# A two-stage conditioned residual kernel: x of half the tiles transposed in 32x32 squares on VectorE, with new chunks, banks and orders

## The chip, the cores and the metric

One core of one Trainium2 chip. The metric is the time of one execution on the device in microseconds; lower is better.

## The reference

`x` is (64, 64, 256) float32: 64 batches of S = 64 tokens with D = 256 features; `cond_512` is (64, 128). All is float32.

```
# first stage: each batch has its own scales from cond @ gamma and offsets from cond @ beta
w_down = down_project * (cond @ down_gamma) + cond @ down_beta     # per batch, (256, 64)
act    = relu(x @ w_down)                                          # (B, S, 64)
w_up   = up_project * (cond @ up_gamma) + cond @ up_beta           # per batch, (64, 256)
x      = x + (act @ w_up + x)
# second stage
styles = cond @ (affine_w / sqrt(128)).T + affine_b
dcoefs = rsqrt(sum((weight * styles) ** 2, axis=2) + 1e-8)
y      = clip((x * styles) @ weight.T * dcoefs + bias, -256, 256)
out    = x + y
```

## The kernel before

The 4096 tokens are cut into 8 tiles of T = 512 (8 batches). Inside, the features lie on the 128 partitions, in two chunks (c = 0, 1: features 0 to 127 and 128 to 255), and tokens on the free axis, so every tile is transposed on the way in and out.

The beta terms make rank-one parts: x @ (down * g + b) is g times (x @ down) plus b times the sum of x over the features. So each tile has a product and a sum. For one tile:
- `transpose_in` (line 677): 8 transposes of 128x128 on TensorE from `x_nat` into `ps_io`; ScalarE copies them to `hT` (`evacuate_x`, line 240). Tile 0 goes in two halves (`transpose_first`, `evacuate_first`).
- `pair_x` (GpSimd, 575): the two chunks of hT added.
- `down_project` (701): TensorE, the two halves of the tile's tokens side by side on 64 columns each. `down_sum` (714): the paired x against ones.
- VectorE multiplies both with tables and adds (`scale_down`, `sum_down`), ScalarE makes the rounded ReLU (`relu_high`), VectorE its remainder (`relu_low`): an fp32r high and a low part.
- `up` (722): five fp32r products, two for each chunk and one for the sum of act, which ScalarE copies to `act_sum` (`evacuate_sum`).
- VectorE scales and adds `hT` (`scale_up`, `add_up`); GpSimd makes the offset product and sum (`offset_scale`, `offset_add`) and multiplies by the styles (`modulate`), giving `xm`. For tile 4 the offset product is on VectorE.
- `linear(t, o)` (735): the 256x256 weight in fp32, for output chunk o.
- Demodulation, bias, clip and residual add: ScalarE with scale and bias for each batch (8 instructions of 64 columns a chunk), or VectorE in two instructions (`demodulate`, `clip_low`, chunk 1 of tiles 1, 3, 4, 5, 6), then VectorE's `finish` into `z`.
- `transpose_out` (690): 8 transposes into `ps_io`; ScalarE copies to `out_nat` (`evacuate_out`), SP stores.

The last tile runs in two halves (`end_...`), so that the end is short. One matrix product of fp32 stands in the trace as two records.

Tables are computed once: `down_tables`, `up_tables`, `styles`, `norms` with a Newton step for the root. They need cond transposed, `affine_w` transposed (`transpose_affine`) and the weight transposed (`transpose_weight`).

The order on each engine is written out by hand at the end of each engine's block, and the engines meet in semaphores. An instruction that waits holds all behind it on its engine. PSUM: `ps_io` (two banks) is shared by transposes in and out, `ps_down` holds down product and sum of one tile (tile 1 borrows a bank of `ps_y`), `ps_sum` the sum of act, `ps_up` and `ps_y` two banks each.

SP's queue issues x tile 0 in four parts, `down_project`, x 1, the tables, the weight and x 2 to 7 (lines 186 to 197), then the stores. ScalarE's queue loads cond, the down tables and the vectors. Eight products of 64 columns of ones run ahead of the first transposes (line 819).

## Time and profile before

| | |
|---|---|
| median of 2 runs | 83.65 us (83.61 to 83.69) |
| profiled execution | 82.34 us |
| its span, first to last instruction | 80.5 us |
| TensorE busy, share | 72.5 us, 90% |
| VectorE, ScalarE, GpSimd | 75%, 67%, 73% |
| granted TensorE clock, mean | 0.994 |
| read from HBM, written | 5.15 MB, 4.19 MB |

The page gives each engine's busy time and 40 slices of it, the chain of waits that ended last and the costliest groups. In the rows, PE is a TensorE product, PEld its weight load, DVE is VectorE, ACT ScalarE, POOL GpSimd and SPq the SyncE queue. L743 is line 743 of the kernel. A row of groups ends with the busy time, the mean of one in ns, and the idle time before them.

### The profile page before, as it was taken

The numbers are of one execution on the slowest core, as the hardware profiler recorded it, in microseconds if no ns is written. First come the engines' busy times: TensorE is split into PE (matmuls) and PEld (weight loads), VectorE is DVE, ScalarE is ACT, GpSimd is POOL, SyncE is SP. The second block draws the span as 40 slices with busy tenths as digits, with TensorE's granted clock in tenths as the row PEclk, the third lists the DMA queues.
The fourth block names the chain that finished last, engine by engine and source line by source line (L and its number), as shares of the span: only waits on it lengthen the run. The fifth ranks groups of instructions, "written<-read, shape, count | busy, mean of one in ns | idle before, by whom it ended". The sixth has DMA issues, their size and how long they took to land.

```text
span 80.5 us, 1252 instructions
## 1 busy us (share of the span) xinstructions
PE 72.5 (90%) x388; PEld 45.6 (57%) x388; DVE 60.0 (75%) x104; ACT 53.8 (67%) x131; POOL 58.8 (73%) x41
## 2 busy tenths in 40 slices
PE   5956995998989999999999999999999999999820
PEld 5624683776866535843664465647448465587600
DVE  1000179099799789899799969998999989989830
ACT  0362670695695579983957999469889496198740
POOL 3005460099989999999999999999799999990000
PEclk9999999999999999999999999999999999999997
DMA  1979799996000000000000000734240520701895
GB/s 24 261 224 309 226 289 286 368 349 220 7 0 0 0 0 4 0 0 8 4 0 0 0 0 22 238 122 139 94 166 0 193 80 0 260 0 59 267 312 144
DMA packets 10734, 9.42 MB, mean 117 GB/s; under 512 B 1060, under 2 KB 10728, under 8 KB 10728
## 3 DMA queue, kind: packets, MB, share of 16 engines
q1 hardware_dynamic: 10352, 9.24, 36.2%
q10 hardware_dynamic: 376, 0.10, 0.5%
q8 instruction: 3, 0.05, 0.2%
q14 instruction: 3, 0.02, 0.1%
HBM read 5.15 MB, written 4.19 MB: 116 GB/s over the span
## 4 chain that ended last, share of the span: by engine, by line
PE 76%; DMA 8%; SPq 7%; ACT 2%; DVE 2%; issue 2%
PE ps_y L743 26%; DMA x_nat<-in_x_dram 8%; PE ps_io L697 8%; PE ps_io L686 8%; PE ps_down L711 8%; PE ps_up L731 6%; PE ps_up L732 5%; PE ps_down L718 4%; PE ps_sum L733 2%; PE ps_y L754 2%; PE ps_up L754 2%; PE ps_sum L743 2%; PE ps_down L743 2%; SPq L187 2%; SPq L191 1%
## 5 line engine op out<-in xcount | busy, mean ns | idle before, releaser
L261 ACT ACTIVATE ps_y<-ps_y,vec_cols,demod 128x64 f32<-128x64 f32 x64 | 19.4, 400 | 4.9 <-PE ps_y L743 4.9
L743 PE MATMUL ps_y<-xm,wT 128*128 128x512 f32 x48 | 21.7, 592 | 0.0
L580 POOL TENSOR_TENSOR x_pair<-hT 128x512 f32<-128x512 f32 x8 | 10.2, 1273 | 10.6 <-ACT hT L236 5.4
L595 POOL TENSOR_TENSOR hT<-hT,off_sc 128x1024 f32<-128x1024 f32 x7 | 16.5, 2362 | 0.2
L743 PEld LDWEIGHTS ps_y<-xm,wT 128*128 128x128 f32 x48 | 9.0, 189 | 8.7 <-issue 8.1
L601 POOL TENSOR_TENSOR xm<-hT,style 128x1024 f32<-128x1024 f32 x7 | 13.3, 1903 | 0.3
L586 POOL TENSOR_TENSOR off_sc<-act_sum,up_tab 128x1024 f32<-128x1024 f32 x6 | 11.4, 1901 | 0.6 <-ACT act_sum L255 0.6
L392 DVE TENSOR_TENSOR ps_up<-ps_up,up_tab 128x1024 f32<-128x1024 f32 x8 | 9.8, 1228 | 2.6 <-PE ps_sum L733 2.5
L405 DVE TENSOR_TENSOR hT<-ps_up,hT 128x1024 f32<-128x1024 f32 x8 | 9.8, 1222 | 0.2
L242 ACT ACTIVATE hT<-ps_io 128x1024 f32<-128x1024 f32 x7 | 7.2, 1029 | 3.9 <-PE ps_io L686 3.9
L270 ACT ACTIVATE out_nat<-ps_io,shift 128x1024 f32<-128x1024 f32 (+1 forms) x9 | 8.1, 934 | 2.2 <-PE ps_io L697 1.9
L421 DVE SCALAR_TENSOR_TENSOR z<-ps_y,hT 128x512 f32<-128x512 f32 x12 | 8.2, 687 | 0.7 <-ACT ps_y L261 0.5
L686 PE MATMUL ps_io<-ident,x_nat 128*128 128x128 f32 x56 | 7.5, 277 | 1.3 <-DMA x_nat<-in_x_dram 0.9
L711 PE MATMUL ps_down<-hT,dp_sb 128*64 128x256 f32 x56 | 7.6, 392 | 0.7 <-ACT hT L236 0.7
L697 PEld LDWEIGHTS ps_io<-ident,z 128*128 128x128 f32 x56 | 6.3, 141 | 2.9 <-issue 2.8
L686 PEld LDWEIGHTS ps_io<-ident,x_nat 128*128 128x128 f32 x56 | 6.1, 141 | 3.3 <-issue 1.7
L697 PE MATMUL ps_io<-ident,z 128*128 128x128 f32 x56 | 7.4, 275 | 0.1
L731 PE MATMUL ps_up<-act_hl,up_hi 128*128 128x512 f32 x16 | 7.0, 440 | 0.2 <-DVE hT L405 0.2
L711 PEld LDWEIGHTS ps_down<-hT,dp_sb 128*64 128x64 f32 x56 | 3.4, 136 | 5.3 <-issue 3.4
L732 PE MATMUL ps_up<-act_hl,up_lo 128*128 128x512 f32 x16 | 6.3, 395 | 0.0
L471 DVE COPY down_tab<-ps_up 128x64 f32<-128x64 f32 x1 | 0.2, 225 | 7.1 <-PE ps_up L772 7.1
L255 ACT ACTIVATE act_sum<-ps_sum 128x512 f32<-128x512 f32 x7 | 4.2, 599 | 2.0 <-PE ps_sum L733 1.8
(105 smaller groups left out, 109.7 us busy)
## 6 DMA issues: line engine op xcount, KB each, us to landing
x_nat<-in_x_dram SPq DMA_DIRECT2D x7, 512.0 KB, 8.7
out_dram<-out_nat SPq DMA_DIRECT2D x5, 512.0 KB, 2.9
out_dram<-out_nat SPq DMA_DIRECT2D x4, 256.0 KB, 2.3
x_nat<-in_x_dram SPq DMA_DIRECT2D x4, 128.0 KB, 2.4
out_dram<-out_nat SPq DMA_DIRECT2D x4, 128.0 KB, 2.4
w_sb<-in_L_cond_weight_dram SPq DMA_DIRECT2D x1, 256.0 KB, 4.9
up_sb<-n_L_cond_up_project_dram SPq DMA_DIRECT2D x2, 64.0 KB, 4.2
aff_sb<-in_L_cond_affine_w_dram SPq DMA_DIRECT2D x1, 128.0 KB, 4.0
```

What stands on the lines that cost most here:

```text
L261: last = act.activation(tokens, tokens, ACT.Relu, bias=vec_cols[:, DC + c:DC + c + 1], scale=demod[:, c, t * TB + b:t * TB + b + 1])
L392: dve.tensor_tensor(by_batch(ps_up[:]), by_batch(ps_up[:]), per_batch(up_tab[:, 0, :, batches(t)]), ALU.mult).then_inc(up_scaled, 1)
L580: pool.tensor_tensor(x_pair[:, t % 2], hT[:, t, 0], hT[:, t, 1], ALU.add).then_inc(x_paired, 1)
L586: pool.tensor_tensor(by_batch(off_sc[:, t % 2]), sums, per_batch(up_tab[:, 1, :, batches(t)]), ALU.mult).then_inc(off_scaled, 1)
L595: pool.tensor_tensor(hT[:, t], hT[:, t], off_sc[:, t % 2], ALU.add).then_inc(x2_ready, 1)
L601: pool.tensor_tensor(by_batch(xm[:, t % 3]), by_batch(hT[:, t]), per_batch(style2[:, :, batches(t)]), ALU.mult).then_inc(xm_ready, 1)
L686: last = pe.transpose(ps_io[:, c * T + j * P:c * T + (j + 1) * P], x_nat[:, t, j, c * P:(c + 1) * P], ident[:])
L697: last = pe.transpose(ps_io[:, j * D + c * P:j * D + (c + 1) * P], z[:, t % 3, c, j * P:(j + 1) * P], ident[:])
L711: pe.matmul(down_bank(t)[half * H:(half + 1) * H, 0], dp_sb[:, c], hT[:, t, c, halves(half)], start=(c == 0), stop=(c == DC - 1))
L731: pe.matmul(ps_up[:, c], up_hi[:, c * P:(c + 1) * P], act_hl[:, t % 2], start=True, stop=False)
L732: pe.matmul(ps_up[:, c], up_lo[:, c * P:(c + 1) * P], act_hl[:, t % 2], start=False, stop=True)
L743: last = pe.matmul(y_bank(t, o), wT[:, c, o * P:(o + 1) * P], xm[:, t % 3, c], start=(c == 0), stop=(c == DC - 1))
```

## The change

x of tiles 0 to 3 is loaded so that 32 tokens lie on 32 partitions and each quarter of the features on a quarter of the partitions (four loads of 32 partitions a tile, runs of 64 features, 256 bytes). One VectorE instruction for each tile (`transpose_x`) transposes all 32x32 squares, straight into `hT`, with no PSUM and no copy. Then feature 2k + c lies on partition k, so chunks are the even and odd features everywhere (`chunk`): weights of `up`, `linear`, the tables, the transposes in of tiles 4 to 7 and the outputs of `transpose_out` in PSUM have a step of two elements. `down_project`'s weight is loaded to match, in runs of 512 bytes.

Down product and sum of tile t lie in bank t % 2 of `ps_d`, which the sum of act takes over after them; so `down_project(t)` waits for the copy of sum t - 2. Only tiles 2 to 5 have their chunks added on GpSimd; for 0, 1, 6 and 7 `down_sum` reads both chunks of hT, in twice the products. The warm-up is 5 + 2 + 3 fp32r products of 512 columns. No offset product is on VectorE. Demodulation is a VectorE multiply and a ScalarE ReLU with bias for five chunks (`clip_low` on ScalarE), the same on VectorE for one, all in ScalarE for the others. The last tile is stored in two halves of 256 KB instead of four quarters. x 2 is loaded ahead of `affine_w` and the weight, half of x 0 on ScalarE's queue. The orders of all engines are new.

```diff
+    SQ = 32
+    Q = P // SQ
+    F = T // SQ
-    DEMOD_ON_DVE = (1, 3, 4, 5, 6)
-    OFFSET_ON_DVE = (4,)
+    SQUARED = (0, 1, 2, 3)
+    THROUGH_PE = tuple(t for t in range(TILES) if t not in SQUARED)
+    PAIRED = (2, 3, 4, 5)
+    OFFSET_ON_DVE = ()
+    MULTIPLIED = ((1, 4, 6), (1, 3, 5))
+    x_squares = rows.rearrange("(t f r) (q e) -> t q r f e", r=SQ, q=Q, f=F)
+    def chunk(columns, c):
+        return columns.rearrange("p (k c) -> p k c", c=DC)[:, :, c]
...
-            return ps_y[:, 0].rearrange("p (g t) -> p g t", g=2) if t == 1 else ps_down[:]
+            return ps_d[:, t % 2].rearrange("p (g t) -> p g t", g=2)
+        def sum_bank(t):
+            return ps_d[:, t % 2]
+        def load_square(eng, t, q):
+            eng.dma_start(x_in[q * SQ:(q + 1) * SQ, t].rearrange("p (f e) -> p f e", f=F),
+                          x_squares[t][q]).then_inc(x_loaded[t], 16)
+            def load(t):
+                if t in SQUARED:
+                    for q in range(Q):
+                        load_square(sp, t, q)
+                else:
+                    sp.dma_start(x_in[:, t].rearrange("p (j d) -> p j d", j=TJ), x_tiles[t]).then_inc(x_loaded[t], 16)
+            load_square(sp, 0, 0)
+            load_square(sp, 0, 1)
+            sp.dma_start(dp_sb[:], down_project.rearrange("(p c) h -> p c h", c=DC)).then_inc(dp_in, 16)
+            load(1)
             for part in range(2):
                 sp.dma_start(up_sb[part * H:(part + 1) * H, :], up_project).then_inc(up_in, 16)
-            sp.dma_start(aff_sb[:], affine_w.rearrange("(c p) w -> p c w", p=P)).then_inc(aff_in, 16)
             sp.dma_start(ugb_sb[:, 0], up_gamma).then_inc(ugb_in, 16)
             sp.dma_start(ugb_sb[:, 1], up_beta).then_inc(ugb_in, 16)
+            load(2)
+            sp.dma_start(aff_sb[:], affine_w.rearrange("(c p) w -> p c w", p=P)).then_inc(aff_in, 16)
             sp.dma_start(w_sb[:], weight.rearrange("(o p) c -> p o c", p=P)).then_inc(w_in, 16)
-            for n in range(2, TILES):
-                sp.dma_start(x_nat[:, n], x_tiles[n]).then_inc(x_loaded[n], 16)
+            for t in range(3, TILES):
+                load(t)
...
-            def end_store(part, o):
-                blocks, cols = slice(part * TJ // 2, (part + 1) * TJ // 2), slice(o * P, (o + 1) * P)
-                sp.wait_ge(end_out[part * DC + o], 1)
-                sp.dma_start(out_tiles[LAST][:, blocks, cols], out_nat[:, LAST, blocks, cols]).then_inc(out_stored, 16)
+            def end_store(part):
+                blocks = slice(part * TJ // 2, (part + 1) * TJ // 2)
+                for o in range(DC):
+                    sp.wait_ge(end_out[part * DC + o], 1)
+                sp.dma_start(out_tiles[LAST][:, blocks], out_nat[:, LAST, blocks]).then_inc(out_stored, 16)
...
             act.dma_start(cond_sb[:], cond).then_inc(cond_in, 16)
+            load_square(act, 0, 2)
+            load_square(act, 0, 3)
...
+            def clip_low(t, c):
+                act.wait_ge(y_scaled[c], MULTIPLIED[c].index(t) + 1)
+                act.activation(y_bank(t, c), y_bank(t, c), ACT.Relu,
+                               bias=vec_cols[:, 1, c:c + 1]).then_inc(clipped(t, c)[0], 1)
...
+            def transpose_x(t):
+                dve.wait_ge(x_loaded[t], 16 * Q)
+                dve.transpose(hT[:, t].rearrange("p c t -> p (c t)"),
+                              x_in[:, t].rearrange("p (f s c) -> p c f s", c=DC, s=SQ)).then_inc(xT_squared, 1)
...
+            relu_high(7)
             evacuate_sum(6)
-            relu_high(7)
-            demodulate(4, 0)
+            demodulate(4, 1)
             evacuate_out(3)
+            clip_low(4, 0)
             evacuate_sum(7)
             demodulate(5, 0)
             evacuate_out(4)
-            demodulate(6, 0)
+            demodulate(6, 1)
+            clip_low(6, 0)
+            end_demodulate(0, 0)
             evacuate_out(5)
+            evacuate_end(0, 1)
+            end_clip_low(1, 1)
+            evacuate_out(6)
+            evacuate_end(1, 1)
+            evacuate_end(1, 0)
             evacuate_end(0, 0)
-            evacuate_out(6)
-            evacuate_end(0, 1)
-            evacuate_end(1, 0)
-            evacuate_end(1, 1)
         @block.vector
...
+            transpose_x(0)
             down_tables()
-            dve.wait_ge(dtab_sb, 1)
+            transpose_x(1)
             scale_down(0)
             sum_down(0)
-            up_tables()
+            transpose_x(2)
             relu_low(0)
             scale_down(1)
+            up_tables()
             sum_down(1)
-            dve.wait_ge(utab_sb, 1)
             scale_up(0)
+            add_up(0)
             relu_low(1)
-            add_up(0)
+            transpose_x(3)
+            add_eps()
             scale_down(2)
+            scale_up(1)
             sum_down(2)
-            scale_up(1)
+            add_up(1)
+            scale_down(3)
             relu_low(2)
...
             def down_sum(t):
-                pe.wait_ge(x_paired, t + 1)
-                for half in range(2):
-                    last = pe.matmul(down_bank(t)[half * H:(half + 1) * H, 1], ones[:], x_pair[:, t % 2, halves(half)],
-                                     start=True, stop=True)
+                if t in PAIRED:
+                    before = PAIRED.index(t)
+                    pe.wait_ge(x_paired, before + 1)
+                    for half in range(2):
+                        last = pe.matmul(down_bank(t)[half * H:(half + 1) * H, 1], ones[:],
+                                         x_pair[:, before % 2, halves(half)], start=True, stop=True)
+                else:
+                    for c in range(DC):
+                        for half in range(2):
+                            last = pe.matmul(down_bank(t)[half * H:(half + 1) * H, 1], ones[:],
+                                             hT[:, t, c, halves(half)], start=(c == 0), stop=(c == DC - 1))
                 last.then_inc(down_ps, 1)
...
+            warm_up(5)
+            transpose_cond()
+            warm_up(2)
+            down_tables()
+            warm_up(3)
             down_project(0)
-            down_tables()
-            transpose_in(1, 0)
             down_sum(0)
+            down_project(1)
             transpose_affine()
+            down_sum(1)
             up_tables()
-            down_project(1)
-            down_sum(1)
-            transpose_in(2, 0)
-            pe.wait_ge(dtab_sb, 1)
-            pe.wait_ge(affT_sb, 3)
-            pe.wait_ge(up_lo_ready, 1)
             up(0)
-            transpose_in(3, 0)
-            down_project(2)
-            down_sum(2)
             transpose_weight()
             styles()
+            down_project(2)
+            transpose_in(4)
+            down_sum(2)
+            norms()
             up(1)
-            transpose_in(4, 0)
-            norms()
-            transpose_in(5, 0)
+            transpose_in(5)
             down_project(3)
             down_sum(3)
+            transpose_in(6)
+            linear(0, 1)
             up(2)
-            pe.wait_ge(wT_sb, 1)
-            pe.wait_ge(style_sb, 1)
-            pe.wait_ge(ssq_ready, 1)
-            linear(0, 1)
-            pe.wait_ge(wT_sb, 1)
-            pe.wait_ge(newton, 4)
+            transpose_in(7)
+            down_project(4)
             linear(0, 0)
-            down_project(4)
             down_sum(4)
-            transpose_in(6, 0)
             up(3)
             linear(1, 1)
+            down_project(5)
+            transpose_out(0)
             linear(1, 0)
-            down_project(5)
-            transpose_in(7, 0)
             down_sum(5)
             up(4)
             linear(2, 1)
+            down_project(6)
             linear(2, 0)
-            down_project(6)
-            transpose_out(0, 8)
             down_sum(6)
+            transpose_out(1)
             up(5)
             linear(3, 1)
-            transpose_out(1, 8)
             linear(3, 0)
             down_project(7)
+            transpose_out(2)
             down_sum(7)
-            transpose_out(2, 8)
             up(6)
+            linear(4, 1)
             linear(4, 0)
-            linear(4, 1)
-            transpose_out(3, 8)
+            transpose_out(3)
             up(7)
+            linear(5, 1)
             linear(5, 0)
-            linear(5, 1)
-            transpose_out(4, 8)
+            transpose_out(4)
             linear(6, 1)
             linear(6, 0)
+            end_linear(0, 1)
             end_linear(0, 0)
-            transpose_out(5, 8)
-            end_linear(0, 1)
+            transpose_out(5)
+            end_transpose(0, 1)
+            end_linear(1, 0)
+            end_linear(1, 1)
+            transpose_out(6)
+            end_transpose(1, 1)
+            end_transpose(1, 0)
             end_transpose(0, 0)
-            end_linear(1, 0)
-            transpose_out(6, 8)
-            end_linear(1, 1)
-            end_transpose(0, 1)
```

## Rows read from the trace of the kernel before

**Rows 1.** The page: busy time of all engines; PE's 40 slices.

```profile
PE 72.5 (90%) x388; PEld 45.6 (57%) x388; DVE 60.0 (75%) x104; ACT 53.8 (67%) x131; POOL 58.8 (73%) x41
...
PE   5956995998989999999999999999999999999820
```

**Rows 2.** The chain of waits in order of time: start us, us, what.

```profile
6.87 6.76 DMA x_nat<-in_x_dram
...
13.68 1.09 PE ps_io L686 x8
14.77 0.23 PE ps_up L731
...
19.47 0.22 issue
...
22.00 1.03 ACT hT L242
...
30.47 1.01 PE ps_down L711 x8
31.49 0.43 PE ps_down L718 x4
...
47.59 0.43 PE ps_up L731
...
65.80 0.88 PE ps_io L697 x8
66.68 1.72 PE ps_sum L743 x4
...
74.94 0.88 PE ps_y L754 x4
...
77.80 0.47 ACT out_nat L276
```

**Rows 3.** Windows of 5 us: busy and count by engine, granted clock, DMA share, GB/s.

```profile
5.00:10.00 5.00, 3.58 (x32) 2.35 (x32) 0.28 (x2) 2.12 (x5) 2.00 (x2) 1.00 0.89 277
10.00:15.00 5.00, 4.14 (x33) 3.15 (x32) 3.60 (x9) 1.84 (x7) 1.26 (x1) 1.00 0.97 302
15.00:20.00 5.00, 4.75 (x35) 3.25 (x34) 3.87 (x6) 3.96 (x9) 4.02 (x3) 1.00 0.96 310
```

**Rows 4.** DMA queues, 3 to 4 us, ScalarE's queue: packets, MB, share of 16 engines.

```profile
q10 hardware_dynamic: 215, 0.05, 22.7%
```

**Rows 5.** DMA queues, 16 to 18 us, SP's queue.

```profile
q1 hardware_dynamic: 707, 0.70, 109.7%
```

**Rows 6.** Timeline of TensorE, 8 to 14 us: start us, us, instruction.

```profile
9.75 0.44 PE L780 MATMUL ps_up<-ident,aff_sb 128*128 128x128 f32 x2
...
10.27 1.10 PE L787 MATMUL ps_y<-condT,ugb_sb 128*128 128x64 f32 x8
```

**Rows 7.** Groups by line and shape: busy us, mean ns, idle before.

```profile
L261 ACT ACTIVATE ps_y<-ps_y,vec_cols,demod 128x64 f32<-128x64 f32 x64 | 19.4, 400 | 4.9 <-PE ps_y L743 4.9
...
L392 DVE TENSOR_TENSOR ps_up<-ps_up,up_tab 128x1024 f32<-128x1024 f32 x8 | 9.8, 1228 | 2.6 <-PE ps_sum L733 2.5
...
L270 ACT ACTIVATE out_nat<-ps_io,shift 128x1024 f32<-128x1024 f32 x5 | 5.6, 1115 | 1.4 <-PE ps_io L697 1.1
...
L731 PEld LDWEIGHTS ps_up<-act_hl,up_hi 128*128 128x128 f32 x16 | 3.0, 188 | 1.8 <-issue 1.5
...
L452 DVE RECIPROCAL dm_r<-ps_y 128x128 f32<-128x128 f32 x1 | 0.9, 948 | 0.0
...
L365 DVE MEMSET ones_r<- 128x128 f32 x1 | 0.2, 165 | 0.0
...
L362 DVE MEMSET ones<- 128x64 f32 x1 | 0.1, 112 | 0.8 <-PEq L916 0.8
```

**Rows 8.** Timeline of ScalarE near the end of the span.

```profile
74.98 1.26 ACT L270 ACTIVATE out_nat<-ps_io,shift 128x512 f32<-128x512 f32 x2 [0.84 <-PE ps_io L697]
```

**Rows 9.** DMA queues, 4.2 to 4.4 us, SP's queue.

```profile
q1 hardware_dynamic: 87, 0.03, 58.9%
```

More of the change, by code:

```diff
@@ new lines, in transpose_cond, with down_tables @@
+            def transpose_cond():
+                pe.wait_ge(ident_ready, 1)
+                pe.wait_ge(cond_in, 16)
+                pe.transpose(cond_ps, cond_sb[:], ident[0:B, 0:B]).then_inc(condT_ps, 1)
+            def down_tables():
+                pe.wait_ge(condT_sb, 1)
+                pe.wait_ge(dgb_in, 32)
+                for g in range(2):
+                    for half in range(2):
+                        mine = condT[:].rearrange("k (t h b) -> k h t b", h=2, b=HB)[:, half]
+                        last = pe.matmul(down_tab_ps[half * H:(half + 1) * H, g * TILES * HB:(g + 1) * TILES * HB],
+                                         dgb_sb[:, g], mine, start=True, stop=True)
+                last.then_inc(dtab_ps, 1)
@@ new lines, in transpose_affine, with up_tables @@
+            def transpose_affine():
+                pe.wait_ge(aff_in, 16)
+                pe.wait_ge(vec_in, 32)
+                for c in range(DC):
+                    pe.transpose(affine_ps[:, c * P:(c + 1) * P], aff_sb[:, c], ident[:])
+                for c in range(DC):
+                    last = pe.transpose(vec_ps[:, :, c], chunk(vec_rows[:], c), ident[0:2, 0:2])
+                last.then_inc(affT_ps, 1)
+            def up_tables():
+                pe.wait_ge(condT_sb, 1)
+                pe.wait_ge(ugb_in, 32)
+                for g in range(2):
+                    for c in range(DC):
+                        last = pe.matmul(up_tab_ps[:, (g * DC + c) * B:(g * DC + c + 1) * B],
+                                         chunk(ugb_sb[:, g], c), condT[:], start=True, stop=True)
+                last.then_inc(utab_ps, 1)
```

444 lines of the change are left out of this document (213 added, 231 removed).

## The prediction

> **What bounds the kernel now.** I read the page's busy shares and slices first: TensorE is busy 90% of the span, VectorE 75%, GpSimd 73%, ScalarE 67%, and PE's digits are nines from slice 13 to the last three [rows 1]. Then the chain of waits, in order of time. It has three parts [rows 2]. The head, 13.68 us, ends in 6.76 us of waiting for x of tile 2. The middle, from the transposes of tile 2 at 13.68 us to the last `end_linear` (over at 75.83 us), is TensorE alone, but for 22.00 to 23.03 us, which is a ScalarE copy under which the norms' products run, and two pieces of 0.22 us and less. The tail, 4.7 us, is one demodulation, clip, add, transpose, copy and store. So a gain must start the continuous stretch earlier, take TensorE work out of it, or shorten the tail. `up(0)` starts at 14.77 us; what TensorE still has to do from there is 61.06 us, of which 0.7 is idle (0.04, 0.22, about 0.37 after the norms, 0.07), so 60.4 us.
>
> The prices of that work, from the chain [rows 2]: eight transposes 0.88 us, or 1.09 with a fresh start; a `down_project` of 8 records 1.01; a `down_sum` over paired x of 4 records 0.43; the first product of `up` 0.23, or 0.43. Four records at 0.43 make eight at 0.86, so 1.01 holds a seam of 0.15. A seam of 0.15 to 0.20 us stands at every change between the 64-column products (down) and the 128-column ones.
>
> **The head after the change.** `up(0)` now waits, on TensorE's own queue, for `transpose_affine`, `down_sum(1)` and `up_tables`, which stand before it, and the load of `affine_w` is issued behind the twelve loads of x 0 to 2. So the first question is when `aff_sb` lands. Tiles 0 to 3 come in runs of 256 bytes, 2048 for a tile against 512 of 1 KB. The ScalarE queue's packets between 3 and 4 us are nearly all of 256 bytes: 22.7% of 16 engines for 1 us, over 215, is 17 ns each [rows 4]. A 1 KB packet is 109.7% of 2 us of 16 engines over 707, 50 ns [rows 5]. So four runs cost 68 ns where one cost 50, and a tile 2.2 us where it cost 1.6. Ahead of the end of `aff_sb` stand 6144 + 256 packets at 17 ns, 384 at 50 ns (`up`, `ugb`) and 448 of 512 bytes, which I put halfway at 33 ns: 143 us of engine time, 8.9 us over 16, and 9.5 us at the engines' mean share of 0.94 over 5 to 20 us [rows 3]. Packets start near 2 us, so `aff_sb` is there at about 11.9 us with its receipt. Then TensorE needs 0.6 for the affine transposes, 9.75 to 10.27 us with the small one [rows 6], 1.2 for `down_sum(1)`, now eight records with its seams, and 1.1 for `up_tables`: `up(0)` at 14.8 us.
>
> The other road is not later. By the same sum tile 2 is there at 11.4 us, VectorE's `transpose_x(2)` ends at 12.6 and `relu_low(0)` some 0.9 later. VectorE's queue now has `transpose_x(1)` ahead of `scale_down(0)` and `transpose_x(2)` ahead of `relu_low(0)`, so two loads hold everything behind them; with x 1 there at about 7.7 us the first doesn't bite. The square transposes have no row before. The nearest is the 128x1024 multiply, 1.23 us, which I take. From below, memsets of 64 and 128 columns at 112 and 165 ns make 0.9 us; from above, the slowest VectorE row, the reciprocal at 948 ns for 128 columns, would be 7.6 us for 1024 and put `up(0)` near 20 us [rows 7]. I keep both ends.
>
> So what is removed in the head, 24 transposes and three copies of ScalarE, was hidden behind the wait for x 2 anyway, and `up(0)` stays where it was: 14.77 against 14.8, **0.0 us**. The ten warm-up products (0.23 to 0.46 us each) lie before x 0 is transposed, at about 6 us, and cost nothing.
>
> **The middle.** Nothing but TensorE's sum counts while no other engine is late.
> - Tile 3 no longer passes through TensorE: -1.0 us. (Tiles 4 to 7 still do; 0 to 2 were before 14.77.)
> - Tiles 6 and 7 lose their pair additions, so `down_sum` reads both chunks, 8 records for 4: +0.43 twice, +0.9 us. For tiles 0 and 1 this falls before `up(0)` and is counted there.
> - The new order splits the down products more: from `up(0)` on there are 11 groups of them against 8, each with two seams. 6 seams at 0.16: +1.0 us.
> - The idle 0.7 us mostly goes: the norms stand before `up(1)` and two banks serve down and sum in turn. Walking the waits through with these durations, `up(1)` starts at 20.8 us, `down_project(3)` at 23, `up(2)` at 27.3, `up(3)` at 33 (32.95 before, but with tile 7 already transposed), and I find only 0.2 us of idling: -0.5 us. What is next behind is `relu_low(2)` on VectorE, 0.7 us ahead of `up(2)`.
>
> GpSimd gives away four pair additions (1.3 us each), ScalarE four copies; VectorE gets four transposes and loses four clips and an offset product. All three lie beside TensorE, so that relief is worth nothing by itself. Sum of the middle: -1.0 + 0.9 + 1.0 - 0.5 = **+0.4 us**.
>
> **Strides.** The even/odd chunks make weight reads 8 bytes apart, and `transpose_out` writes PSUM 8 bytes apart. No row has a strided one. The weights of `up` load in 188 ns under products that come every 233 [rows 2, 7]; under those of `linear`, every 429, a doubling stays hidden, for `up` it would cost 4 x 0.14 a tile, 4.6 us in all. For the writes, an `up` product writes 512 packed columns in 0.23 us, 0.9 ns for 8 bytes; a transpose of 128 columns takes 0.11 us, 0.85 ns a column, so one column in each 8 bytes is no faster than what PSUM takes already [rows 2]. I take 0, and twice the time (+0.88 us x 7) as the other end. The Trainium skill, "Advanced Engine Details and Errata", section "PSUM Cachelines", speaks against the change here: it says that any access that isn't contiguous slows products significantly. No row of this case has such a write; by that rule the time is the third rival's.
>
> **The tail.** The last two `end_linear` end one output transpose earlier (-0.9), but ScalarE now has in a row, from the end of `linear(5,0)`, 0.87 us before `linear(6,1)` starts: a demodulation of tile 5 (8 x 0.30), out 4 (1.1), a demodulation of tile 6 (2.45), a clip (0.6, as half of out 5), half of a demodulation (1.2), out 5 in two (1.3), an end copy and a clip (1.0), out 6 (1.3) and three end copies (1.5) [rows 7, 8]. That is 12.9 us and ends 12.0 us after `linear(6,1)` starts; before it ended 78.27 - 66.68 = 11.6 [rows 2]. The stores are two of 256 KB for four of 128, with the last landing in the same 2.3 us. **+0.4 us.**
>
> Sum: 0.0 + 0.4 + 0.4 = +0.8 us. The profiled execution took 82.34 us (span 80.5); the median of the runs is 83.65, 1.3 above it, so the sum goes on that: 84.5 us.
>
> **Rivals.**
> *Small runs are handed out slowly.* Between 4.2 and 4.4 us, when `dp_sb` (256-byte runs) is in flight, SP's queue moves 87 packets in 0.2 us with its engines only 59% busy [rows 9]: 435 a microsecond, or 4.7 us for a tile against 2.3. Tiles 1 and 2 lie ahead of `aff_sb` on that queue, x 0 is split over two. `up(0)` comes 4.8 us later, and all of it is passed on: 89.3 us, slower. It decides once a tile takes over 2.7 us. Against it: in other stretches both queues together pass more. The Trainium skill, "SBUF — State Buffer", section "Door 1: The DMA port swizzle", says 32 partitions reach half of the ports, 189 GB/s measured for 1 MiB; by that a tile takes 2.8 us, which is this rival in its mildest form, 85.5 us. No row has such a transfer.
> *The seams go.* Their place is each first product of a group. If the new order has weights and operands ready a group ahead and they vanish, all 22 (3.5 us) go: 81.0 us, faster. It decides from 2.5 us of them on. For it, `up` behind transposes has none; against it, every change of width has one [rows 2].
> *Strided writes double the output transposes:* 84.5 + 6.2 = 90.7 us.
> *The end is as short as before and the DMA engines are full from the start* (0.6 us): 83.5 us.
>
> **Chances.** Forecast 0.50, by itself 83.1 to 86.1 us, of which 0.15 lies over +2%; slow runs 0.13; seams 0.15; strided writes 0.10; short end 0.12. Faster by over 2% (about what a measurement tells from no change) 0.15; within it 0.35 + 0.12 = 0.47; slower 0.15 + 0.13 + 0.10 = 0.38. The range runs from 81.4 to 89.6 us: it leaves out most of the strided case and half of the seams case. The slow reciprocal-like transpose (about 90) is left out too.
>
> **What the changed profile would show.** x tiles 1 and 2 landing 2.2 to 2.5 us apart; VectorE transposes of 1.2 us; `up(0)` within 0.7 us of 14.8; output transposes still 0.88 for eight; `down_project` still 1.01; PE digits of nine from slice 7 or 8; last copy of ScalarE waiting for ScalarE, not for TensorE. Wrong if `up(0)` comes after 16 us or before 13.5, if TensorE idles over 1 us between `up(0)` and the tail, or if seams or transposes have another price.

## The result and the profile after

The changed kernel takes 86.39 us (median of 11 runs, 86.03 to 86.83), the kernel before beside it 83.17 (10 runs); the ratio is 1.052, interval 1.046 to 1.058: slower. Its profiled execution took 86.42 us with a span of 84.6, against 82.34 and 80.5. Times are medians of all executions, but each ratio compares only the fast executions of the two kernels on the same chip (here those of before at 81.5 to 82.6 us), and where none stands the executions of a kernel differ too much among themselves for one.

The page after, its busy times and slices (DMA is the mean busy share of 16 engines), and the packets:

```profile
PE 75.5 (89%) x367; PEld 46.4 (55%) x367; DVE 60.0 (71%) x101; ACT 52.2 (62%) x129; POOL 55.8 (66%) x38
...
PE   2960999999999999999999999999999999999800
...
DMA  0999999999920000000070000600520510240786
...
DMA packets 16346, 9.42 MB, mean 111 GB/s; under 512 B 9106, under 2 KB 16340, under 8 KB 16340
```

TensorE's share of the span is nearly that of before [rows 1]. New is the hole of TensorE in the fourth slice; the DMA engines are full to the eleventh. The chain of waits after, in order of time (start us, us, what):

```profile
9.73 4.83 DMA aff_sb<-in_L_cond_affine_w_dram
...
14.60 0.44 PE ps_io L758 x2
...
15.36 1.01 PE ps_d L841 x8
16.38 1.09 PE ps_y L768 x8
17.47 0.29 PE ps_up L852
...
23.43 0.29 PE ps_up L852
...
29.94 0.23 PE ps_up L852
...
63.56 0.87 PE ps_io L816 x8
...
69.92 3.44 PE ps_d L870 x8
...
81.04 0.36 ACT out_nat L345
```

Against [rows 2] the 4.08 us of span come apart at two points, the first product of `up(0)` and the start of `linear(6, 1)`:

| | before | after | more | forecast |
|---|---|---|---|---|
| head, to `up(0)` | 14.77 | 17.47 | 2.70 | 0.0 |
| middle, to `linear(6, 1)` | 51.91 | 52.45 | 0.54 | 0.4 |
| tail, to the end | 13.86 | 14.70 | 0.84 | 0.4 |

The middle follows the forecast step by step: less 2.7 us, `up(1)` starts at 20.7 (20.8 forecast) and `up(2)` at 27.2 (27.3).

**The loads.** SP's queue from 7 to 8 us, when nearly all packets are of 256 bytes: packets, MB, share of 16 engines. Below it the packets of all queues from 2 to 12 us:

```profile
q1 hardware_dynamic: 682, 0.17, 133.7%
```

```profile
DMA packets 6675, 1.98 MB, mean 198 GB/s; under 512 B 6097, under 2 KB 6675, under 8 KB 6675
```

133.7% of 16 engines for 1 us is 21.4 us of engine time over 682 packets: 31 ns each, where I had taken 17 [rows 4]. (A share over 100% means that packets of an engine overlap, so 31 ns is what a packet takes, not what it blocks.) What passes is 682 packets a microsecond here and 668 from 2 to 12 us, so a tile of 2048 takes 3.0 to 3.1 us; I had 2.2. So x 1 lands at 9.68 us (forecast 7.7), x 2 at 14.26 (11.4) and `affine_w` at 14.55 (11.9). From there TensorE needs the forecast 2.9 us to `up(0)`: in this execution the landing is 2.65 of the head's 2.70 us.

**TensorE's rate.** The timeline of TensorE in the head:

```profile
1.54 2.50 PE L737 MATMUL ps_up<-ones_r 128*128 128x512 f32 x5 [1.54 <-DVE ones_r L436]
...
8.43 0.64 PE L750 MATMUL ps_y<-condT,dgb_sb 128*64 128x32 f32 x8 [2.90 <-DMA dgb_sb<-in_L_cond_down_beta_dram]
9.01 1.65 PE L737 MATMUL ps_up<-ones_r 128*128 128x512 f32 x3
10.59 1.98 PE L828 MATMUL ps_d<-hT,dp_sb 128*64 128x256 f32 x8
12.35 1.31 PE L841 MATMUL ps_d<-hT,ones 128*64 128x256 f32 x8
13.49 1.03 PE L828 MATMUL ps_d<-hT,dp_sb 128*64 128x256 f32 x8
```

The first eight down products take 1.98 us; the same work one tile later takes 1.03. So TensorE runs at half rate, 1.2 GHz for 2.4, up to about 13 us, and has done so since its first warm-up products: three of them take 1.65 us here and 0.97 in e2. The warm-up products stand on both sides of 2.90 us of idling and don't bring the full rate. The granted clock of the windows reads 1.00 throughout; in e5, whose head is the same, it reads 0.50 from 9 to 11 us over the same products at nearly the same pace (1.88 us). In this stretch the durations have to be read, not the clock.

**The groups.** The square transposes, the weight loads of the transposes in, the transposes out:

```profile
L440 DVE STREAM_TRANSPOSE hT<-x_in 128x1024 f32<-128x1024 f32 x4 | 5.0, 1244 | 5.4 <-DMA x_in<-in_x_dram 5.3
...
L806 PEld LDWEIGHTS ps_io<-ident,x_in 128*128 128x128 f32 x32 | 4.3, 207 | 0.9 <-issue 0.8
...
L816 PEld LDWEIGHTS ps_io<-ident,z 128*128 128x128 f32 x56 | 6.2, 141 | 2.7 <-issue 2.6
L816 PE MATMUL ps_io<-ident,z 128*128 128x128 f32 x56 | 7.5, 276 | 0.0
```

A square transpose takes 1244 ns (forecast 1230). The output transposes, whose PSUM writes now step over an element, still take 0.87 us for eight (the chain at 63.56), and 276 ns each in the group, against 275 before. The Trainium skill, "Advanced Engine Details and Errata", section "PSUM Cachelines", would have them significantly slower; the trace shows none of it, so the measurement decides. Reading x with a step of two does cost a little: such a weight load takes 207 ns where the packed one of the transposes out takes 141, and eight transposes in take 0.94 or 1.16 us in the chain, for 0.89 or 1.06 before. The weights of `up` and `linear`, which also have a step of two now, load in 195 and 196 ns, for 188 and 189 before, and stay hidden.

**The end.** The DMA engines from 81.4 us, when the last copy is over, to the end, and before from 78.2 us:

```profile
DMA packets 837, 0.80 MB, mean 249 GB/s; under 512 B 59, under 2 KB 837, under 8 KB 837
```

```profile
DMA packets 815, 0.39 MB, mean 170 GB/s; under 512 B 57, under 2 KB 815, under 8 KB 815
```

ScalarE's row is over 11.49 us after `linear(6, 1)` starts (before: 11.59; forecast 12.0), so that part came out better than I thought. But twice the bytes then wait to be moved, and the span ends 3.21 us behind the last copy instead of 2.27.

### The profile page after: what moved, and what is told of

It is laid out like the page before. It is cut to its first block, busy times and chain, and to the rows that moved or that the text cites. A ratio compares the mean times of both kernels' runs of the same rounds, so it can differ in the third digit from the quotient of the medians.

```text
span 84.6 us, 1199 instructions
## 1 busy us (share of the span) xinstructions
PE 75.5 (89%) x367; PEld 46.4 (55%) x367; DVE 60.0 (71%) x101; ACT 52.2 (62%) x129; POOL 55.8 (66%) x38
## 4 chain that ended last, share of the span: by engine, by line
PE 76%; SPq 10%; DMA 6%; ACT 2%; issue 1%; ACTq 0%
PE ps_y L870 25%; PE ps_io L816 8%; PE ps_d L828 7%; DMA aff_sb<-in_L_cond_affine_w_dram 6%; SPq L215 5%; PE ps_up L852 5%; PE ps_io L806 5%; PE ps_up L853 4%; PE ps_d L870 4%; PE ps_d L841 4%; SPq L232 3%; PE ps_d L836 3%; PE ps_d L854 2%; PE ps_y L881 2%; PE ps_up L881 2%; ACT out_nat L338 1%
## 5 line engine op out<-in xcount | busy, mean ns | idle before, releaser
L308 ACT ACTIVATE ps_y<-ps_y,vec_cols,demod 128x64 f32<-128x64 f32 x56 | 17.1, 388 | 4.5 <-PE ps_y L870 4.5
L658 POOL TENSOR_TENSOR off_sc<-act_sum,up_tab 128x1024 f32<-128x1024 f32 x7 | 13.3, 1902 | 2.5 <-ACT act_sum L300 2.5
L643 POOL TENSOR_TENSOR up_lo<-up_sb,up_hi 128x256 fp32r<-128x256 f32 x1 | 0.7, 730 | 14.8 <-ACT up_hi L283 14.8
L293 ACT ACTIVATE act_hl<-ps_d 64x256 fp32r<-64x256 f32 x8 | 3.0, 373 | 11.0 <-DVE ps_d L457 11.0
L828 PE MATMUL ps_d<-hT,dp_sb 128*64 128x256 f32 x64 | 9.5, 422 | 0.0
L440 DVE STREAM_TRANSPOSE hT<-x_in 128x1024 f32<-128x1024 f32 x4 | 5.0, 1244 | 5.4 <-DMA x_in<-in_x_dram 5.3
L300 ACT ACTIVATE act_sum<-ps_d 128x512 f32<-128x512 f32 x8 | 4.8, 600 | 6.4 <-PE ps_d L854 6.4
L828 PEld LDWEIGHTS ps_d<-hT,dp_sb 128*64 128x64 f32 x64 | 4.2, 146 | 4.8 <-issue 3.3
L737 PE MATMUL ps_up<-ones_r 128*128 128x512 f32 x10 | 5.4, 678 | 1.5 <-DVE ones_r L436 1.5
L450 DVE TENSOR_TENSOR sum_sc<-ps_d,down_tab 128x256 f32<-128x256 f32 x8 | 3.4, 421 | 3.8 <-PE ps_d L841 3.3
```

The source lines that it names most:

```text
L308: last = act.activation(tokens, tokens, ACT.Relu, bias=vec_cols[:, 1, c:c + 1], scale=demod[:, c, t * TB + b:t * TB + b + 1])
L658: pool.tensor_tensor(by_batch(off_sc[:, t % 2]), sums, per_batch(up_tab[:, 1, :, batches(t)]), ALU.mult).then_inc(off_scaled, 1)
L828: pe.matmul(down_bank(t)[half * H:(half + 1) * H, 0], dp_sb[:, c], hT[:, t, c, halves(half)], start=(c == 0), stop=(c == DC - 1))
```

## The experiments

The start of `up(0)` in the table is that of the timeline, 0.2 us ahead of the chain's.

| kernel | `up(0)` us | time, us | ratio (interval) |
|---|---|---|---|
| before | 14.53 | 83.17 | |
| changed | 17.27 | 86.39 | 1.052 (1.046 to 1.058) |
| e1 128 partitions | 15.77 | 85.75 | 1.033 (1.022 to 1.044) |
| e2 1 KB runs | 14.75 | 84.93 | 1.021 (1.008 to 1.034) |
| e9 both | 15.31 | 84.61 | 1.029 (1.021 to 1.036) |
| e3 `affine_w` early | 16.67 | 86.19 | 1.039 (1.023 to 1.056) |
| e4 head's order | 16.59 | 85.84 | 1.038 (1.028 to 1.047) |
| e13 head mended | 14.35 | 87.42 | |
| e16 mended, loads as before | 14.62 | 84.13 | 1.011 (1.004 to 1.017) |
| e5 end's order | 16.85 | 86.13 | 1.045 (1.024 to 1.065) |
| e6 down work grouped | 17.08 | 85.80 | 1.039 (1.011 to 1.067) |
| e7 pairs kept | 17.30 | 86.00 | 1.046 (1.034 to 1.058) |
| e8 before, two tiles grouped | 15.17 | 82.18 | 0.994 (0.988 to 1.000) |
| e11 before, two end stores | 14.79 | 83.04 | 1.002 (0.997 to 1.008) |
| e12 before, `up(0)` first | 15.16 | 83.30 | |
| e14 before, gaps filled | 15.68 | 82.31 | 0.995 (0.990 to 0.999) |
| e15 before, filled and grouped | 14.30 | 81.45 | 0.988 (0.981 to 0.995) |

The changed kernel, e5, e6 and e7 have the same head, and their `up(0)` starts between 16.85 and 17.30 us: differences of under half a microsecond in this column say little.

### The pattern of the loads: e1, e2, e9

The edits, shortened. With them the tiles hold other values, so these kernels don't compute the reference; the bytes and the instructions behind the loads are the same.

```diff
 def load_square(eng, t, q):
-    eng.dma_start(x_in[q * SQ:(q + 1) * SQ, t]..., x_squares[t][q])
+    # e1: 128 partitions, 256-byte runs
+    eng.dma_start(x_in[:, t, quarter q] as (g e), rows.rearrange("(t g p) (q e) -> t q p g e", ...)[t][q])
+    # e2: 32 partitions, 1 KB runs
+    eng.dma_start(x_in[q * SQ:(q + 1) * SQ, t] as (j d), x_tiles[t][q * SQ:(q + 1) * SQ])
+    # e9: 128 partitions, 1 KB runs
+    eng.dma_start(x_in[:, t, q * D:(q + 1) * D], x_tiles[t][:, q])
```

> Loads of x 0 to 3 go to 128 partitions in the same four parts and the same runs of 256 bytes; the tokens and features land elsewhere, so the values of those tiles are others, with the same amount of work. If the short runs alone make the loads slow (theory R), packets of 256 bytes stay at 27 to 28 ns in the mean, aff_sb lands at 14.2 to 14.8 us as now (14.55) and the time stays within 0.5 us of the changed kernel's. If it is the quarter of the partitions that each load reaches (theory Q), packets fall to 17 or 18 ns, aff_sb lands near 12 us, and up(0), which then waits for the road through relu_low(0), starts 0.5 to 2 us earlier.

> Loads of x 0 to 3 still go to 32 partitions each, but in runs of 1 KB (512 for a tile instead of 2048); the values of those tiles are others, with the same amount of work. Theory R (short runs): 1 KB packets near 50 ns, aff_sb lands at 10 to 11 us and up(0) starts 1 to 3 us earlier than 17.3. Theory Q (a quarter of the partitions): the loads stay at about 180 to 200 GB/s, the 1 KB packets take 80 ns or more, and aff_sb still lands after 13.5 us.

> The changed kernel with each quarter of tiles 0 to 3 loaded as 128 partitions of 1 KB runs (the values in the tile are then others; the same number of loads, the same bytes, the same VectorE transposes). It is the load pattern of before with all else of the change kept. With 256-byte runs on 32 partitions the first product of up(0) started at 17.27 us, on 128 partitions at 15.77, with 1 KB runs on 32 partitions at 14.75. Theory A (the packets alone make the head late): both gains don't add up fully, since the other road (x 2 landed, 1.24 us of transpose, relu_low) is next; up(0) at 14.0 to 14.8 us, span 81.5 to 82.1, time 84.2 to 84.8, ratio to before 1.005 to 1.025; what is left over the kernel before is the middle's 0.25 and the end's 1.1. Theory B (the order of the loads, down tables behind x 0 and affine_w behind x 2, sets the head): up(0) not before 16 us, ratio 1.03 or more.

The windows from 2 to 12 us of e1, e2 and e9, in this order (DMA share and GB/s at the end):

```profile
2.00:12.00 10.00, 8.15 (x35) 4.61 (x36) 2.72 (x3) 1.60 (x3) 0.00 (x0) 1.00 1.18 236
```

```profile
2.00:12.00 10.00, 7.55 (x43) 4.17 (x42) 4.19 (x7) 1.94 (x4) 0.00 (x0) 1.00 1.11 246
```

```profile
2.00:12.00 10.00, 9.13 (x39) 5.20 (x40) 2.74 (x4) 1.60 (x3) 0.00 (x0) 1.00 0.92 268
```

198 GB/s in the changed kernel, 236 on all partitions, 246 with long runs, 268 with both; before it was 261. Both halves of the pattern cost, and neither theory holds alone. In e1 a packet of SP's queue takes 26 ns in the mean of this window, for 31 in the changed kernel, not 17 or 18; `up(0)` came 1.5 us earlier, as theory Q said. In e2 a packet takes 61 ns, between theory R's 50 and theory Q's 80, and `affine_w` lands at 12.03 us, not at 10 to 11; `up(0)` came 2.5 us earlier, as theory R said. The Trainium skill, "SBUF — State Buffer", section "Door 1: The DMA port swizzle", gives 189 GB/s for 32 partitions; 198 is near it, but e2 moves 246 on as few, so that figure isn't the limit here. The Trainium skill, "DMA: Bandwidth & Descriptors", section "Specifications", wants at least 512 bytes for the full rate; e2 and e9 agree.

But e9, with the better loads, starts `up(0)` later than e2. Its TensorE waits for no load after 6.35 us; its down products run at half rate (first fence, e9), those of e2 don't (second):

```profile
8.51 1.98 PE L827 MATMUL ps_d<-hT,dp_sb 128*64 128x256 f32 x8
10.27 1.57 PE L840 MATMUL ps_d<-hT,ones 128*64 128x256 f32 x8
```

```profile
8.40 1.08 PE L828 MATMUL ps_d<-hT,dp_sb 128*64 128x256 f32 x8
9.31 1.03 PE L841 MATMUL ps_d<-hT,ones 128*64 128x256 f32 x8
```

That is 1.44 us on the road to `up(0)`. So of e9's theory A the time holds (84.61 us), but not `up(0)` (15.31 against at most 14.8) nor the span (82.7 against at most 82.1), and the ratio lies just over its 1.025; theory B's 16 us fails too. A third cause, the rate, stands beside the loads.

### The order of the head: e3, e4, e13, e16

e3 issues `affine_w` ahead of x 2. e4 also puts the down tables ahead of ScalarE's half of x 0 and drops `warm_up(3)`. e13 keeps the slow loads and mends rate and order:

```diff
+            sp: affine_w ahead of load(2)
 tensor:
-            warm_up(2)
-            down_tables()
-            warm_up(3)
-            down_project(0)
+            warm_up(9)
+            down_project(0)
+            down_tables()
 scalar:
-            relu_high(0)
-            round_up()
+            round_up()
+            relu_high(0)
 vector:
-            transpose_x(2)
             relu_low(0)
             scale_down(1)
             up_tables()
             sum_down(1)
+            transpose_x(2)
```

e16 is e13 with e9's loads.

> affine_w is issued ahead of x 2, nothing else. Theory A (up(0) is late because affine_w comes last): aff_sb lands near 10.5 us, up(0) starts at 15 us and the time falls by 2 to 2.7 us. Theory B (the road through transpose_x(2) and relu_low(0), which ends at 16.98 us, is as late): up(0) starts at 17.0 to 17.5 us and the time moves by less than 0.6 us.

> affine_w ahead of x 2, the down tables ahead of ScalarE's half of x 0, and the last three warm-up products left out. If the late down tables and the slow warm-up products hold the second road (down_project(0) at 10.6 us), down_project(0) starts at 8 to 8.6 us and up(0) then waits for x 2 alone: its load (about 14.2 us), 1.25 and 0.9 us, so 16.4 to 16.7 us, 0.7 to 1.0 us earlier, and the time falls by as much. If the products at half rate are what counts, nothing comes of it: up(0) at 17.2 or later.

> The changed kernel with its slow loads kept and the head's order mended: affine_w loaded ahead of x 2; nine warm-up products where TensorE idled from 5.5 to 8.4 us, and the first down products ahead of the down tables; on VectorE x 2 transposed behind relu_low(0) and the sum of tile 1; on ScalarE the rounding of the up weights ahead of relu_high(0). Theory R (the rate and the orders cost as much as the loads): the first eight down products run 1.0 to 1.1 us from about 7.8 us in place of 1.98 from 10.6, affine_w is there at 12 us (x 2's 2048 packets no longer ahead of it, 2.9 us), the affine transposes, down_sum(1) and up_tables take 2.7 us behind it: up(0) at 14.7 to 15.2 us, span 82.1 to 82.6, ratio to before 1.01 to 1.03. Theory L (the loads alone set the head; x 2 is now later by affine_w's place and holds up down_project(2)): up(0) comes early but TensorE then idles over 0.8 us before down_project(2), span 83.4 or more, ratio over 1.035.

> The mended head of e13 with each quarter of tiles 0 to 3 loaded as 128 partitions of 1 KB runs (other values in the tiles, as in e9). If the loads are the one thing that binds (theory L): up(0) at 13.6 to 14.4 us, no wait for x of tile 4 and no lower granted clock behind it, the stretch to the last end_linear 60.4 us as in the changed kernel, the end 6.7 us behind that: span 80.8 to 81.5, ratio to before 1.00 to 1.01. If the order itself leaves TensorE waiting (rival): an idle stretch of over 0.5 us between up(0) and up(1) by another engine, span 82 or more, ratio over 1.015.

In e3 `affine_w` lands at 11.33 us, yet `up(0)` starts only 0.6 us earlier and the time moves by 0.2: theory B. e4's `up(0)`, 0.7 us earlier, lies in its forecast, but not by the mechanism of the forecast: x 0, now behind the down tables, landed at 8.29 us, so `down_project(0)` started at 9.61, not at 8 to 8.6, and at half rate. Three roads end within a microsecond (`affine_w`; x 2 ahead of `relu_low(0)` in VectorE's queue; the half-rate products), and taking one away shows the next.

What goes with the rate: of the nine kernels that leave TensorE idle in that stretch of the head, eight have the first down products at half rate and e2 at the full one; e13 and e16, which fill it with warm-up products, have them at the full rate (1.08 us, from 7.85 and 8.16 us). That is one trace of each, so it points at the gap and doesn't prove it.

e13 brought `up(0)` to 14.35 us, ahead of the kernel before, but the time didn't follow: 85.53 to 88.54 us. The chain of waits of its traced execution, the one of 88.54 us:

```profile
13.53 6.06 DMA x_in<-in_x_dram
...
19.63 1.22 PE ps_io L806 x8
20.85 1.05 PE ps_d L836 x4
...
24.33 0.43 PE ps_up L853
```

and two of its windows:

```profile
20.00:24.00 4.00, 4.00 (x21) 3.13 (x20) 1.19 (x2) 1.43 (x3) 4.00 (x3) 0.60 0.90 287
24.00:30.00 6.00, 6.00 (x32) 4.41 (x32) 4.25 (x8) 2.43 (x5) 5.45 (x4) 0.70 0.01 3
```

TensorE stands ready for x of tile 4 and idles 1.95 us for it. In this execution its granted clock falls behind that: it reads 0.50 in each microsecond from 21 to 27 (0.60 and 0.70 are the means of the two windows), and an `up` product takes 0.43 us for 0.23. That fall is not in every execution: the mean granted clocks of the four are 0.954, 0.976, 1.000 and 0.977, and the one at 1.000 took 85.53 us with a span of 83.6. The wait by itself makes that span, by an estimate from rows: 84.6 of the changed kernel, less 2.92 for the earlier `up(0)`, plus 1.95, is 83.6. So the wait takes two thirds of what the better head gains, and the fall of the clock 2 to 3 us on top.

The loads of tiles 0 to 3 are thus too slow for the tiles behind them as well. In the changed kernel the late head hides that wait: tile 4 lands at 20.08 us, TensorE comes to it at 20.60. Of e13's theory L the span of 83.4 or more holds even at the full clock, but the wait is for tile 4, not for x 2. In e16, with the loads of before, the same head has no wait for tile 4, no fall of the clock there, and no idle stretch between `up(0)` and `up(1)`, as its theory L said; its spans, 81.6 to 82.4 us, lie over the forecast 80.8 to 81.5, and its ratio just over 1.01. So the loads alone bring the ratio from 1.052 to 1.029 (e9), the loads and the head's order together to 1.011 (e16); the 0.9 us that remain are less than the 1.4 of middle and tail.

### The end: e5 and e11

e5 moves the last tile's first half ahead (copy, store and transpose of part 0 before those of tile 6). e11 edits the kernel before:

```diff
-            def end_store(part, o):
+            def end_store(part):
...
-            end_store(0, 0)
             store(6)
-            end_store(0, 1)
-            end_store(1, 0)
-            end_store(1, 1)
+            end_store(0)
+            end_store(1)
```

> The changed kernel with the first half of the last tile finished, transposed, copied and stored ahead of the copy of tile 6, so that only the second half is stored last. From the last end_linear product to the end of the span it takes 6.67 us now, 3.2 of it behind ScalarE's last copy (2.27 before the change). If two stores of 256 KB so close together are what makes the end long, ScalarE's last copy ends at 81.1 us, 2.3 to 2.6 us remain behind it, and the time falls by 0.8 to 1.3 us. If the copies of ScalarE alone set it, it falls by 0.3 us or less.

> The kernel before with its last tile stored as the changed kernel does it: two stores of 256 KB, each behind both copies of its half, in place of four of 128 KB, and behind the two of tile 6. Theory T (the end is set by how many bytes are still to be moved once the last copy is done, at some 340 KB a microsecond): the last store moves 256 KB in place of 128, +0.38 us; the last copy still ends near 78.3 us, the span's end comes 2.6 to 2.7 us behind it (2.27 before), span 80.9, ratio 1.004 to 1.006. In the changed kernel two such stores and half of tile 6 stand behind the last copies, 768 KB, hence its 3.17 us. Rival R (a store's receipt costs the same 2.3 us whatever its size, as I predicted): span 80.5, ratio 1.00; the 0.9 us of the changed end then come from elsewhere.

e5 failed: its last copy ended at 80.64 us, but the span at 84.5, so the end behind it grew to 3.9 us, and the time fell by under 0.3 us. SP's timeline:

```profile
78.26 0.37 SPq L252 DMA_DIRECT2D out_dram<-out_nat  x1
79.34 1.57 SPq L246 DMA_DIRECT2D out_dram<-out_nat  x2
81.01 0.45 SPq L252 DMA_DIRECT2D out_dram<-out_nat  x1
```

Issuing an output store takes 0.37 us while the engines are free; these two took 1.57 together, behind the store issued at 78.26, and the last was issued 0.37 us late. Part of this is not e5's order: e1 and e6, whose end is that of the changed kernel, also have an issue stretched to 0.7 us there, and end 3.76 and 3.68 us behind the last copy. In e11 the last copy ended at 78.54 and the span 2.60 us behind it, for 2.27: +0.33 where theory T said +0.38; the time didn't move (83.04 us against 83.27, ratio 1.002, 0.997 to 1.008). The times can't tell T from R, but the traces can: in before, the changed kernel, e5 and e11 alike the last packet ends 0.74 or 0.75 us ahead of the span's end. What comes behind the bytes is the same; what differs is how long the bytes take.

### The middle: e6, e7, e8

e6 puts `down_sum` right behind `down_project` for tiles 4 to 7; e8 does so for tiles 5 and 6 of the kernel before; e7 sets `PAIRED = (2, 3, 4, 5, 6, 7)` in the changed one.

> The changed kernel with down_sum of tiles 4 to 7 straight behind their down_project: four groups of 64-column products fewer. If seams between the widths cost 0.15 to 0.20 us each and nothing else is late, up(0) to the last end_linear takes 1.2 to 1.4 us less (60.4 now) and the time falls by as much. If VectorE needs the lead that the split gives it, or the seams don't add up, it takes 0.5 us less or nothing.

> The changed kernel with the chunks of tiles 6 and 7 added on GpSimd again, in the places that they had before: eight records fewer on TensorE, 0.86 us. GpSimd gets 2.6 us more. If GpSimd has room, the time falls by 0.8 to 0.9 us. If GpSimd is so near the bound that xm comes later than TensorE wants it, TensorE idles and the time stays or rises.

> The kernel before with down_sum(5) and down_sum(6) straight behind their down_project. By the seams (2 groups fewer, 4 seams of 0.15 to 0.20 us) it is 0.6 to 0.8 us faster than before. If the paired x of tile 6 or 5 comes later than that place, it is the same or slower.

The chain of e6. (`down_project(5)` at 38.37 waits for the copy of sum 3, which frees its bank.)

```profile
35.57 2.14 ACT ps_y L308 x7
37.71 0.52 ACT act_sum L300
38.23 0.14 issue
38.37 1.08 PE ps_d L828 x8
...
45.52 1.02 PE ps_d L828 x8
46.53 0.86 PE ps_d L841 x8
```

Grouped, `down_project` and the direct sum take 1.02 + 0.86, the seams are gone. But the end of `end_linear` came only 0.71 us earlier after `up(0)`, not 1.3: ScalarE, with `evacuate_sum` behind its demodulations, is now the later one at 38.37; the time fell by 0.6 us. In e8 nothing was late: from `up(0)` to the last `end_linear` 60.35 us against 61.06, four seams at 0.18; 82.18 us against 82.96, ratio 0.994 (0.988 to 1.000). In e7 nothing was gained: the stretch is 60.46 us against 60.44, and the chain runs through GpSimd:

```profile
41.77 1.27 POOL x_pair L650
43.04 1.86 POOL off_sc L658
...
58.29 2.38 POOL hT L667
```

### The kernel before, again: e12, e14, e15

e12 puts `up(0)` ahead of `transpose_in(2, 0)` in e8. e14 adds 14 products of 64 columns in two idle stretches of before's head; e15 is e14 with e8's grouping.

```diff
+            for _ in range(6):
+                pe.matmul(ps_y[0:H, 0, 0:H], ones[:], ones[:], start=True, stop=True)
             transpose_first(1)
+            for _ in range(8):
+                pe.matmul(ps_y[0:H, 0, 0:H], ones[:], ones[:], start=True, stop=True)
             down_project(0)
```

> The kernel before with up(0) ahead of the transposes of tile 2 on TensorE, and down_project and down_sum of tiles 5 and 6 side by side. In the trace of before TensorE idles 0.86 us up to 13.68, for x of tile 2, while what up(0) reads has been ready since VectorE's relu_low(0) ended at 12.86. Theory A (the head's wait for x 2 can be filled): up(0) starts at 12.9 to 13.0, the transposes of tile 2 follow it at 14.1 with x there, TensorE's stretch starts 0.8 us earlier and nothing later waits longer: span 79.6 to 79.8, time 82.2 against 83.0, ratio 0.990, or 0.985 with the grouping's part. Rival B (another engine takes over: tile 2's copy, pair addition and down products now come 0.4 us later for what follows them, so the gain is given back before down_sum(2) or up(2)): ratio 0.995 to 1.00, with TensorE idle between 17 and 30 us by more than before.

> The kernel before with 14 small products of the warm-up's kind (64x64, results unused) in TensorE's idle stretches of the head: six ahead of the second half of x 0's transposes (idle for 0.87 us), eight ahead of down_project(0) (idle 0.69 us). In the profiled execution of before, down_project(0) took 1.08 us; in three later profiles of it with edits elsewhere, 1.97, and all up to about 10.5 us at half rate, up(0) then 0.3 to 0.6 us later. Spans of before lie at 79.8 to 80.8 in some runs and at 81.2 to 81.9 in others. Theory W (whether TensorE is back at half rate in the head makes that difference, and idle stretches bring it): down_project(0) takes 1.08 us, up(0) starts by 14.8, and the median falls by 0.5 to 1.0 us, ratio 0.988 to 0.994. Rival (the difference has another source, or the added products don't hold the rate): no change, ratio 0.998 to 1.003.

> The same with down_project and down_sum of tiles 5 and 6 side by side on TensorE. The grouping alone shortened TensorE's stretch from up(0) to the last end_linear from 61.06 to 60.35 us (four seams of 0.16 to 0.18). If both gains hold, they add up: the stretch 60.35 again, up(0) by 14.8, span 79.8 to 80.0, time 81.6, ratio 0.978 to 0.988. If only the grouping holds: 0.990 to 0.995, as it had alone.

e12 shows no gain: six executions from 81.73 to 84.01 us, 83.30 in the median, against 83.27. Its traced execution, that of 84.01 us, has TensorE at half rate to about 12 us, so `up(0)` starts at 15.16 us and not at 12.9 to 13.0: the start that theory A needs was never reached. And in its chain the transposes of tile 3 wait for ScalarE's copy of tile 2 out of the same bank, a copy that `up(0)` used to cover:

```profile
16.57 0.89 PE ps_io L686 x8
...
17.48 1.03 ACT hT L242
...
18.64 1.07 PE ps_io L686 x8
```

e14: 82.31 us against 82.84, ratio 0.995 (0.990 to 0.999). Its traced execution took 83.48 us, one of four of twelve at 83.4 to 84.1, and has the down products at half rate, with no idle stretch ahead of them:

```profile
6.86 1.86 PE L830 MATMUL ps_y<-ones 128*64 128x64 f32 x15
...
8.62 1.47 PE L711 MATMUL ps_down<-hT,dp_sb 128*64 128x256 f32 x7
```

So filling the gaps doesn't fix the rate in each execution. e15, with the same head, has it at the full rate from 6.7 us in its trace; between them 4 of 18 executions are over 83.2 us, against 5 of 17 of the kernel before, so that the filling makes the full rate more frequent (theory W) isn't shown. e15 took 81.45 us (6 runs, 81.13 to 81.84) against 82.84, ratio 0.988 (0.981 to 0.995): 1.2% under the kernel before, the fastest version here. `up(0)` at 14.30 and the span of 79.6 us fit both gains together; the interval of the ratio also reaches the 0.990 to 0.995 of the grouping alone. Its chain has 1.01 + 0.43 for each grouped pair, and the stretch from `up(0)` is 60.4 us.

## Why the prediction was wrong

- **The range held the time (86.39 in 81.4 to 89.6), the forecast of no change was wrong.** The step that failed is the first: "`up(0)` stays where it was: 14.77 against 14.8, **0.0 us**". It came 2.70 us later, two thirds of the loss, and 2.65 of them stand in one term of its sum, the landing of `affine_w`: 14.55 us for 11.9.
- **The price of a 256-byte packet** is what that term had wrong. I took 17 ns from 215 packets of the lightly used ScalarE queue, and 2.2 us a tile; under load on 32 partitions it is 31 ns and 3.0 to 3.1 us. Partitions and run length each carry part (e1, e2). The same price made the second road late: x 2 at 14.26 us for 11.4. The rival "small runs are handed out slowly" had the right sign and deciding point (over 2.7 us a tile): what came lies between its mild form (2.8 us, 85.5 us in all) and its full one (4.7, 89.3).
- **TensorE's rate in the head** was in no step. The ten warm-up products "cost nothing", as I wrote, but they didn't bring the full rate either; the half-rate products cost up to 1.2 us of `up(0)`'s road in the changed kernel, by the 1.98 and 1.31 us rows against 1.03 each, less where they lie beside the wait for `affine_w`.
- **The reach of the loads.** I followed them to `up(0)` and no further. e13 shows that tile 4 binds next: TensorE waits 1.95 us for it, up to 19.63 us.
- **Square transposes** (1.23 forecast, 1.244 measured), **output transposes** (0.87 for eight) and hidden **weight loads** were right; the strided-writes rival falls.
- **The middle** was right as a sum, +0.54 for +0.4, and in its parts: seams of 0.16 (e8: 0.18), no wait of TensorE. I wrote that the relief of GpSimd "is worth nothing by itself". e7 corrects that: without it the shorter sums gain nothing, because GpSimd is the later one.
- **The tail**, +0.84 for +0.4: the sign was right by luck. ScalarE's row, which was to bring the +0.4, ended 0.1 us earlier than before; "the last landing in the same 2.3 us" is the mis-sized term, 3.21 measured, with 0.80 MB left to move against 0.39.
- **The seams rival** (81.0 us) never arose: the seams stayed. They can be taken away by grouping, and e8 and e15 took four of them.

Open: how `affine_w`, the rate and VectorE's order share the 2.7 us exactly, since each hides another; and what makes the rate rise at about 7 us in one execution and at 10 in another. The Trainium skill, "TensorE: Matmul & The Clock Gate", Part 1, says that this varies from run to run with a phase that the kernel doesn't set. The traces agree that it varies: behind the same head the second eight products take 1.31, 1.03, 1.15 and 1.49 us (changed, e5, e6, e7). They don't show the phase.

## What to carry to other kernels

Price a small transfer by the packets that pass in a microsecond at full load and on as many partitions as it will use, not by a quiet queue, and follow a slower stream to its last consumer, not only to the first. A layout that saves transposes on an engine which is waiting for loads anyway saves nothing and pays in the loads. And what remains to be stored behind the last copy is time: count its bytes.

## What the runs showed of the hardware

- 256-byte runs on 32 partitions: 198 GB/s from 2 to 12 us, at 31 ns a packet (7 to 8 us); on 128 partitions 236; 1 KB on 32 partitions 246; both 268.
- TensorE ran at half rate up to about 13 us in the changed kernel, with 2.90 us of idling in between, and in e14 to about 10 us with none, while the granted clock read 1.00. In e13's traced execution the granted clock read 0.50 from 21 to 27 us, behind 1.95 us of idling; one of its four executions had a mean of 1.000.
- For a transpose in, a weight load that reads every other fp32 element takes 207 ns for 141; for `up` and `linear` 195 and 196 for 188 and 189. fp32 transposes that write every other element of PSUM take what packed ones do, 276 ns for 275.
- Behind the last packet of a store the span ends 0.74 or 0.75 us later, whether 0.39, 0.50 or 0.80 MB were left at the last copy.
- Issuing a 256 KB store on SP's queue takes 0.37 us with the engines free; in e5 two of them took 1.57 us together while an earlier store was moving.
